# Routing steps of VectorE with one operand in PSUM

### Which function is being tuned?

```python
x = x + attention(x, w_q, w_k, w_v, w_o) + x     # 8 sequences of 512 tokens, D = 128, 16 heads of 64
x = layernorm(x)
logits = x @ gate_w                              # 8 experts
top_logits, top_idx = top_k(logits, 2)
combine = sum(one_hot(top_idx, 8) * softmax(top_logits)[..., None], axis=-2)
h = silu(einsum('bsd,edf->ebsf', x, w1))         # F = 256
out = einsum('ebsd,bse->bsd', einsum('ebsf,efd->ebsd', h, w2), combine)
x = layernorm(x + out)
```

### What does the change do?

`tied`, `chosen` and `weight` move from SBUF into the PSUM bank `na(b)`. The logits are read from PSUM bank `nb(b)` directly by the maximum, the subtraction and the two comparisons; a copy in SBUF stays, as their second operand. After it every routing step with two tensor operands has one in PSUM and one in SBUF. `logit_out`, which `sum_to_tokens` and others wait for, is signalled behind the second comparison and no longer behind the copy.

```diff
-                nc.vector.tensor_copy(logit[:], psum[:, nb(b), :].rearrange("p (t m) -> p t m", t=TT)[:, :, 0:NE]
-                                      ).then_inc(s["logit_out"], 1)
+                tied, chosen, weight = in_bank(b)          # slices of psum[:, na(b), :]
+                seen = psum[:, nb(b), :].rearrange("p (t m) -> p t m", t=TT)[:, :, 0:NE]
+                nc.vector.tensor_reduce(top[:], seen, AX.X, ALU.max).then_inc(s["route_step"], 1)
+                nc.vector.tensor_copy(logit[:], seen).then_inc(s["logit_copied"], 1)
+                dve.wait_ge(s["route_step"], ROUTE * b + 1)
+                nc.vector.tensor_tensor(shifted[:], seen, over_experts(top), ALU.subtract).then_inc(s["shifted"], 1)
+                other, own = seen.unsqueeze(2), logit[:].unsqueeze(3)
+                dve.wait_ge(s["logit_copied"], b + 1)
+                nc.vector.tensor_tensor(tied, other.broadcast_to(shape), own.broadcast_to(shape),
+                                        ALU.is_equal).then_inc(s["route_step"], 1)
+                nc.vector.tensor_tensor(above[:], other.broadcast_to(shape), own.broadcast_to(shape),
+                                        ALU.is_gt).then_inc(s["logit_out"], 1)
...
-                nc.vector.tensor_tensor(above[:], above[:], tied[:], ALU.add).then_inc(s["route_step"], 1)
+                nc.vector.tensor_tensor(tied, tied, above[:], ALU.add).then_inc(s["route_step"], 1)
...
-                nc.vector.scalar_tensor_tensor(weight[:], chosen[:], 2.0, expl[:], ALU.is_lt,
+                nc.vector.scalar_tensor_tensor(weight, chosen, 2.0, expl[:], ALU.is_lt,
                                                ALU.mult).then_inc(s["route_step"], 1)
...
-                nc.vector.tensor_tensor(combine[:], weight[:], over_experts(rwsum), ALU.mult).then_inc(s["c_done"], 1)
+                nc.vector.tensor_tensor(combine[:], weight, over_experts(rwsum), ALU.mult).then_inc(s["c_done"], 1)
```

More of the change, by code:

```diff
@@ L150, in attention_moe_kernel @@
         veps, veps2, rstd, rstd2, top, wsum, rwsum = (carve(TT) for _ in range(7))
-        logit, shifted, expl, chosen, weight, combine = (carve(TT, NE) for _ in range(6))
-        above, tied = carve(TT, NE, NE), carve(TT, NE, NE)
+        logit, shifted, expl, combine = (carve(TT, NE) for _ in range(4))
+        above = carve(TT, NE, NE)
         CB, Y, NA, NB = 4, 5, 6, 7
@@ L173, in attention_moe_kernel @@
             accT_in tok_done mv_done rstd_done x1_done x1T_done x1T_hi_done x1T_lo_done
-            logitT_done logitT_out logit_done logit_out shifted route_step exp_logit c_done cT_done cT_hi_done cT_lo_done
+            logitT_done logitT_out logit_done logit_copied logit_out shifted route_step exp_logit c_done cT_done cT_hi_done cT_lo_done
             h_done cb_done silu_done gated g_hi_done g_lo_done y_done
@@ L1093, in x1T_part, with in_bank @@
                                         ALU.subtract).then_inc(s["x1T_lo_done"], 1)
+            def in_bank(b):
+                cells = TT * NE * NE
+                tied = psum[:, na(b), 0:cells].rearrange("p (t e f) -> p t e f", t=TT, e=NE)
+                chosen, weight = (psum[:, na(b), cells + i * TT * NE:cells + (i + 1) * TT * NE].rearrange("p (t e) -> p t e", t=TT)
+                                  for i in range(2))
+                return tied, chosen, weight
             def route1(b):
@@ L1098, in route1 @@
                 wait(dve, s["c_done"], b)
-                nc.vector.tensor_copy(logit[:], psum[:, nb(b), :].rearrange("p (t m) -> p t m", t=TT)[:, :, 0:NE]
-                                      ).then_inc(s["logit_out"], 1)
-                dve.wait_ge(s["logit_out"], b + 1)
-                nc.vector.tensor_reduce(top[:], logit[:], AX.X, ALU.max).then_inc(s["route_step"], 1)
-                dve.wait_ge(s["route_step"], ROUTE * b + 1)
-                nc.vector.tensor_tensor(shifted[:], logit[:], over_experts(top), ALU.subtract).then_inc(s["shifted"], 1)
@@ L1105, in route1 @@
[L1105 to L1111, removed]
@@ L1112, in route1 @@
-                nc.vector.tensor_tensor(tied[:], tied[:], before.unsqueeze(1).broadcast_to(shape),
-                                        ALU.mult).then_inc(s["route_step"], 1)
+                tied, chosen, weight = in_bank(b)
+                seen = psum[:, nb(b), :].rearrange("p (t m) -> p t m", t=TT)[:, :, 0:NE]
+                nc.vector.tensor_reduce(top[:], seen, AX.X, ALU.max).then_inc(s["route_step"], 1)
+                nc.vector.tensor_copy(logit[:], seen).then_inc(s["logit_copied"], 1)
@@ new lines, in route1 @@
+                dve.wait_ge(s["route_step"], ROUTE * b + 1)
+                nc.vector.tensor_tensor(shifted[:], seen, over_experts(top), ALU.subtract).then_inc(s["shifted"], 1)
+                other, own = seen.unsqueeze(2), logit[:].unsqueeze(3)
+                shape = [P, TT, NE, NE]
+                dve.wait_ge(s["logit_copied"], b + 1)
+                nc.vector.tensor_tensor(tied, other.broadcast_to(shape), own.broadcast_to(shape),
+                                        ALU.is_equal).then_inc(s["route_step"], 1)
@@ new lines, in route1 @@
+                nc.vector.tensor_tensor(above[:], other.broadcast_to(shape), own.broadcast_to(shape),
+                                        ALU.is_gt).then_inc(s["logit_out"], 1)
+                dve.wait_ge(s["route_step"], ROUTE * b + 2)
+                nc.vector.tensor_tensor(tied, tied, before.unsqueeze(1).broadcast_to(shape),
+                                        ALU.mult).then_inc(s["route_step"], 1)
+                dve.wait_ge(s["route_step"], ROUTE * b + 3)
+                dve.wait_ge(s["logit_out"], b + 1)
@@ L1114, in route1, with route2 @@
+                nc.vector.tensor_tensor(tied, tied, above[:], ALU.add).then_inc(s["route_step"], 1)
                 dve.wait_ge(s["route_step"], ROUTE * b + 4)
-                nc.vector.tensor_tensor(above[:], above[:], tied[:], ALU.add).then_inc(s["route_step"], 1)
+                nc.vector.tensor_reduce(chosen, tied, AX.X, ALU.add).then_inc(s["route_step"], 1)
+            def route2(b):
+                tied, chosen, weight = in_bank(b)
                 dve.wait_ge(s["route_step"], ROUTE * b + 5)
-                nc.vector.tensor_reduce(chosen[:], above[:], AX.X, ALU.add).then_inc(s["route_step"], 1)
@@ L1119, in route2 @@
-            def route2(b):
+                dve.wait_ge(s["exp_logit"], b + 1)
+                nc.vector.scalar_tensor_tensor(weight, chosen, 2.0, expl[:], ALU.is_lt,
+                                               ALU.mult).then_inc(s["route_step"], 1)
                 dve.wait_ge(s["route_step"], ROUTE * b + 6)
-                dve.wait_ge(s["exp_logit"], b + 1)
-                nc.vector.scalar_tensor_tensor(weight[:], chosen[:], 2.0, expl[:], ALU.is_lt,
-                                               ALU.mult).then_inc(s["route_step"], 1)
+                nc.vector.tensor_reduce(wsum[:], weight, AX.X, ALU.add).then_inc(s["route_step"], 1)
@@ L1125, in route2 @@
                 dve.wait_ge(s["route_step"], ROUTE * b + 7)
-                nc.vector.tensor_reduce(wsum[:], weight[:], AX.X, ALU.add).then_inc(s["route_step"], 1)
+                nc.vector.reciprocal(rwsum[:], wsum[:]).then_inc(s["route_step"], 1)
                 dve.wait_ge(s["route_step"], ROUTE * b + 8)
-                nc.vector.reciprocal(rwsum[:], wsum[:]).then_inc(s["route_step"], 1)
-                dve.wait_ge(s["route_step"], ROUTE * b + 9)
                 wait(dve, s["cT_done"], b)
-                nc.vector.tensor_tensor(combine[:], weight[:], over_experts(rwsum), ALU.mult).then_inc(s["c_done"], 1)
@@ L1133, in _ @@
-            ROUTE = 9
+                nc.vector.tensor_tensor(combine[:], weight, over_experts(rwsum), ALU.mult).then_inc(s["c_done"], 1)
+            ROUTE = 8
             def over_experts(v):
```

### Where does the old version spend its time?

One profiled execution on the slowest core, in us unless ns is written; L12 is line 12 of the kernel. 1 busy time (PEld: TensorE's weight loads), 2 busy tenths in 40 slices (PEclk: granted clock), 3 DMA queues, 4 the chain that ended last, 5 costly groups with the idle time before them and its releaser, 6 DMA issues. The chain is left out here.

```text
span 1129.6 us, 19064 instructions
## 1 busy us (share of the span) xinstructions
PE 1054.5 (93%) x5912; PEld 668.8 (59%) x5912; DVE 792.4 (70%) x1172; ACT 583.2 (52%) x680; POOL 723.3 (64%) x372
## 2 busy tenths in 40 slices
PE   5999999999999999999999999999976988889886
PEld 3655556556665665566656655666545766667664
DVE  6777877767776777677767776776656677776774
ACT  4645455545554555455545554555426555566553
POOL 0687656776676567756765677567654665565665
PEclk8999999999999999999999999999998899999998
DMA  8221111111112111111121111111100000000000
GB/s 186 76 98 67 45 50 47 47 61 47 47 47 79 47 47 47 61 47 47 47 79 47 47 47 61 47 47 47 43 33 10 10 19 20 1 19 19 10 9 19
DMA packets 42106, 52.77 MB, mean 47 GB/s; under 512 B 9440, under 2 KB 28384, under 8 KB 42080
## 3 DMA queue, kind: packets, MB, share of 16 engines
q1 hardware_dynamic: 42080, 52.45, 13.4%
HBM read 6.30 MB, written 2.10 MB: 7 GB/s over the span
## 5 line engine op out<-in xcount | busy, mean ns | idle before, releaser
L984 DVE TENSOR_REDUCE neg_max<-psum 128x2 fp32r<-128x1024 f32 x256 | 295.8, 1217 | 3.9 <-PE psum L526 3.6
L561 PE MATMUL psum<-q_pair,k_pair 64*128 64x512 f32 x1536 | 226.2, 395 | 1.8 <-DVE xT L966 1.0
L835 ACT ACTIVATE probs_even<-psum 128x1024 f32<-128x1024 f32 x128 | 131.4, 1027 | 172.2 <-PE psum L561 164.0
L416 POOL TENSOR_TENSOR w_tab<-x_tok,w_tab 128x1024 fp32r<-128x1024 f32 x64 | 152.1, 2387 | 91.0 <-ACT w_tab L926 91.0
L561 PEld LDWEIGHTS psum<-q_pair,k_pair 64*128 64x128 f32 x1536 | 145.4, 186 | 34.1 <-ACT x_tok L835 11.1
L383 POOL TENSOR_TENSOR probs_sum<-x_tok 128x1024 f32<-128x1024 f32 x32 | 76.8, 2399 | 137.3 <-ACT x_tok L835 137.3
L383 POOL TENSOR_TENSOR probs_sum<-probs_even 128x1024 f32<-128x1024 f32 x32 | 76.7, 2396 | 134.9 <-ACT probs_even L835 134.9
L383 POOL TENSOR_TENSOR probs_sum<-probs_sum,probs_even 128x1024 f32<-128x1024 f32 x64 | 152.9, 2389 | 5.7
L383 POOL TENSOR_TENSOR probs_sum<-probs_sum,x_tok 128x1024 f32<-128x1024 f32 x64 | 151.9, 2373 | 5.7
L835 ACT ACTIVATE x_tok<-psum 128x1024 f32<-128x1024 f32 x128 | 131.1, 1026 | 24.8 <-PE psum L561 13.4
L1171 DVE TENSOR_TENSOR x_tok<-x_tok,psum 128x1024 f32<-128x1024 f32 x64 | 77.9, 1217 | 77.2 <-PE psum L709 47.7
(11 more groups left out here) (116 smaller groups left out, 1900.2 us busy)
## 6 DMA issues: line engine op xcount, KB each, us to landing
xT_cur<-xT SPq DMA_DIRECT2D x32, 512.0 KB, 2.9
wqk_cur<-w_tab SPq DMA_DIRECT2D x63, 256.0 KB, 2.3
wo_cur<-w_tab SPq DMA_DIRECT2D x64, 128.0 KB, 2.0
x_tok<-L_attn_x_dram SPq DMA_DIRECT2D x8, 256.0 KB, 5.2
probs_even<-acc SPq DMA_DIRECT2D x8, 256.0 KB, 2.3
out_dram<-probs_even SPq DMA_DIRECT2D x8, 256.0 KB, 2.3
shift<-max_row SPq DMA_DIRECT2D x64, 4.0 KB
acc<-L_ffn_w_dram SPq DMA_DIRECT2D x1, 1024.0 KB, 6.3
```

Of the source, the lines that this page charges most:

```text
L416: nc.gpsimd.tensor_tensor(g_lo[e % GB], gated[e % 2], bits(g_hi[e % GB]), ALU.subtract).then_inc(s["g_lo_done"], 1)
L561: mm = nc.tensor.matmul(psum[:, 2 * (t % 2) + h, :], left, right, start=(step == 0), stop=(step == 3))
L835: nc.scalar.activation(probs[j][:, :, t, :], psum[:, 2 * (t % 2):2 * (t % 2) + 2, :], ACT.Exp).then_inc(s["exp_done"], 1)
L984: nc.vector.tensor_reduce(neg_max[:, :, t:t + 1], psum[:, coarse_bank(t):coarse_bank(t) + 2, :], AX.X, ALU.max, negate=True).then_inc(s["m ...
```

### What were the times without the change?

| | kernel before |
|---|---|
| median of three runs | 1133.4 us |
| the profiled execution: its own time | 1131.35 us |
| the profiled execution: its span | 1129.6 us |
| TensorE matmuls, busy | 1054.5 us, 93% of the span |
| VectorE, busy | 792.4 us, 70% |
| GpSimd, busy | 723.3 us, 64% |
| ScalarE, busy | 583.2 us, 52% |
| from 978 to 1010 us: TensorE, VectorE, ScalarE, GpSimd busy | 29.35, 22.60, 18.57, 19.03 us of 32 |
| granted TensorE clock from 978 to 1010 us | 0.95 of full speed |
| six hidden products and the start of `second`, full clock | 1003.52 to 1004.98 us |

### What was expected?

TensorE was taken to set the pace in the expert chunks, its one large wait being for `combine`. The sum was 1133.4 - 27 (wait) - 10 (clock) + 6 (new waits), about 1102 us, range 1094 to 1114.

### Faster or slower?

Change in run time: -4.1%.

The changed kernel takes 1088.31 us (median of four runs, 1087.05 to 1088.93). The kernel before, run beside it, has a median of 1134.52 us. The ratio is 0.9594 with a 95% interval of 0.9573 to 0.9616, so some 44 to 48 us were won. The forecast was 1102 us with a range of 1094 to 1114: the direction is right, the gain was larger than the range allowed for.

A forecast was written before the change was run, and what follows sets the result against it.

The forecast's parts named there:

- The mechanism of the hold: VectorE's routing steps with both operands in SBUF are held until GpSimd's instruction ends; the gate, reading PSUM, runs beside it.
- the allowance for new waits: In the chunks, 6 us given back: the chain silu to GpSimd remainder loses its pause, and `logit_out` comes 1.4 us later.
- The wait: TensorE's wait for `combine`: delivered about 1 us after L1123's start instead of 4.5, some 3.9 us off seven chunks, 27 us.
- The clock: Behind the wait TensorE runs at a lower clock; without the idle stretch about 1.4 us a chunk returns, 10 us.
- The rival of the prediction: One-SBUF-operand steps stay held by GpSimd, later `logit_out` adds about 1 us a chunk: 1140 us; chance of slower 0.03.

### Why the gain came, and why it was larger than predicted

The main cause: VectorE's steps that read two SBUF tiles were held until the GpSimd instruction beside them ended, and TensorE, in program order, idled for `combine` because of it: 27.8 us in seven waits, none of which is left in the changed kernel, with a lower clock behind each. Three steps of 32 elements per partition took 1.2 to 2.3 us in place of 0.19. The traces of the kernel before and of the experiments hold 70 executions of such a step with two SBUF inputs that started while GpSimd computed a remainder, and every one ends 0.045 to 0.056 us after that GpSimd instruction. With no operand moved, only GpSimd's work started later, two of them fell to 0.18 and 0.19 us and the kernel took 1104.4 us instead of 1131.3. With one input of one step put back into SBUF, though its result stayed in PSUM, that step took 2.29 us again and the kernel 1100.7 us instead of 1088.3. The Trainium skill, page "SBUF — State Buffer", section "Who interferes with whom", says: "A DVE instruction with two SBUF inputs contends with a GpSimd instruction that reads SBUF". The two runs agree, with the numbers just given. The same section counts inputs and not the result for such instructions, and the 2.29 us of the step that wrote PSUM agrees.

Point by point:

- **The mechanism of the hold was predicted and is shown.** The prediction read the hold from a pattern: the slow steps ended just after GpSimd's, and the gate, with 32 times the elements but one operand in PSUM, did not slow down. In the kernel after, the steps take 191 to 194 ns in the mean. The time fell out of the range because two terms of the sum failed, the size of the wait and the allowance for new waits; with the measured size of one of them the sum gives about 1097 us, with both 1091.
- **The wait.** Predicted: 3.9 us off each of seven chunks, 27 us. Measured between landmarks in one chunk: 4.24 us for the wait with TensorE's restart behind it, and 0.35 us of a wait for the gate just before, 4.6 us in sum or 32 us for seven. The first step that failed is that the prediction let the second half of the routing (from the weighting of the exponentials to `combine`) start where it had started before, and hence `combine` come "roughly when TensorE asks for it". On that path its own figures, about 1 us in place of 4.5, give 3.5 us and not 3.9: with only the second half changed, 0.3 us of each wait was left, 3.7 us gone. It named the subtraction as shortened by a microsecond but followed nobody who waits for it. The exponential waits for it on ScalarE, ahead of the silu, whose result the gate needs, and the second half of the routing stands behind the gate. All of these came earlier, so `combine` was ready 0.35 us before TensorE wanted it. With the subtraction alone held again the kernel took 1096.5 us; with all of the first half in SBUF and only the second half changed it took 1096.3. Both have chunks of 29.2 us against 28.2, so the subtraction is worth 1.0 us a chunk, 7 us in all.
- **The clock.** Predicted: 10 us. In the 3.2 us behind each of the seven idle stretches the granted clock was 0.50 to 0.59 in the mean; the stretch that held it got 1.59 us shorter, 11 us for seven. With TensorE kept busy in the wait and the wait left in place, the grant stayed at 1.00 and a chunk was 1.49 us shorter; the kernel took 1123.8 us instead of 1131.3, a ratio of 0.9918. The term was about right in size and is shown apart from the wait.
- **The allowance for new waits.** This is the second step that failed, and the largest single miss. Predicted: 6 us given back, by the chain from silu to GpSimd's remainder and by the later `logit_out`. Measured: nothing. The part of a chunk that holds none of the gains is 21.29 us in both kernels, and TensorE's waits for gated values fell from 3.9 to 1.6 us. The chain had room: in the profiled chunk every remainder of GpSimd was ready 1.7 us or more before TensorE used it. The later `logit_out` cost nothing either. TensorE waited for it only with the subtraction held again, 0.3 us a chunk, and that chunk was just 0.03 us longer than the one in which the copy gave the signal.
- **The sum.** Adding the missed 5 us of the wait, 1 us of the clock and the 6 us not given back to the predicted 31 us gives 43 us. The two profiled executions differ by 42.5 us in their spans. The medians differ by 46 us (44 to 48 by the interval); the profiled execution of the kernel before lies 3.2 us under its median and that of the changed kernel 0.6 us above, which accounts for the rest. That difference between executions is no part of the mechanism.
- **The rival of the prediction** was that a step with one operand in SBUF stays held, giving 1140 us. It did not happen in any run: with `chosen` back in SBUF, the last multiply, with one input in PSUM, took 0.19 us beside GpSimd's second instruction.

What stays open: whether a GpSimd instruction that reads no SBUF holds VectorE too was not tried.

### What carries over to other kernels?

Where a tiny VectorE step with two SBUF inputs ends just after a GpSimd instruction beside it, time after time, suspect that it is held: compare the start and end times, and put one of its two inputs, not its result, into a free corner of a PSUM bank. Price such a change by following every consumer of each shortened step through the other engines, and count the time at the lower clock behind TensorE's idle stretch as a term of its own. Make an allowance for new waits only where the trace shows a buffer that is ready just in time.

### What did the runs show of the hardware?

- A short and a long wait of TensorE differ here in what follows them. Behind waits of 3.97 us the grant was 0.50 to 0.59 in the mean of the next 3.2 us; waits of 1.6 us, in the kernel with `chosen` back in SBUF, left the grant at 1.00.
- An input in PSUM cost VectorE at most some 10 ns at this size. The steps of 32 elements take 191 to 194 ns with one input in PSUM; with both in SBUF and GpSimd idle they took 185 to 193 ns. The comparisons of 256 elements take 415 to 423 ns against 412 to 413 ns.
- A held step waits for the GpSimd instruction that runs when it starts, not for the next one in the queue. In the profiled chunk of the kernel before, GpSimd's two instructions end at 1012.24 and 1014.54 us. The first step, started at 1010.03, ends at 1012.28; the multiply, started at 1012.76, ends at 1014.59. The Trainium skill, page "SBUF — State Buffer", section "Summary: rules for kernel authors", says that of such two instructions the second to issue is fully blocked until the first finishes. The 2.25 and 1.83 us of the two steps agree.
- The changed kernel still holds one VectorE instruction with two SBUF inputs, the in-place sum of 512 elements in `sumT`, which the trace calls `v`. It takes 0.69 us alone, and 0.78 to 1.48 us in the seven chunks where GpSimd computes a remainder beside it, ending 0.54 to 0.55 us after GpSimd's instruction each time. By these numbers, as an estimate, some 0.55 of its 0.69 us of work came after the hold. In the timeline of the changed kernel, 972 to 976 us, GpSimd ends at 974.15 and the sum at 974.70. No run tried to move this operand, so what it is worth stays open.

```profile
971.75 2.40 POOL L416 TENSOR_TENSOR w_tab<-x_tok,w_tab 128x1024 fp32r<-128x1024 f32 x1
...
973.90 0.80 DVE L1193 TENSOR_TENSOR v<-v,xT 128x512 f32<-128x512 f32 x1
```
